# An attention score ring, token experts in array tiles, and one-hots marked two half taps ahead

**Profile.** The page is one execution under the profiler, slowest core; times in us unless marked ns, Lnnn a source line. Parts: engine busy times, 40 slices in busy tenths (PEclk is TensorE's granted clock), DMA queues, the critical chain, the costliest instruction groups (busy, mean ns, idle before and its releaser), DMA issues. The chain is left out here.

```text
span 21045.3 us, 382676 instructions
## 1 busy us (share of the span) xinstructions
PE 17006.5 (81%) x151985; PEld 12267.5 (58%) x151985; DVE 14265.1 (68%) x26618; ACT 4534.2 (22%) x7052; POOL 6836.6 (32%) x6489
## 2 busy tenths in 40 slices
PE   0777777699789898898988989889898668987585
PEld 0554555433378778787786877868778334443262
DVE  1666666622378878788787887878878388888213
ACT  0555555422210100101001011010110212221212
POOL 0000000000056656566565665656656100000000
PEclk9888888899899999999999999999999689988555
DMA  6000000000022222122221222212212000000000
GB/s 24 2 2 2 2 2 2 3 0 0 12 50 59 50 54 62 47 60 52 53 63 43 61 53 53 63 44 61 55 51 62 15 3 0 0 0 1 6 0 12
DMA packets 617331, 621.50 MB, mean 30 GB/s; under 512 B 412090, under 2 KB 513955, under 8 KB 615019
## 3 DMA queue, kind: packets, MB, share of 16 engines
q0 software_dynamic: 262144, 516.30, 9.2%
q1 hardware_dynamic: 353462, 81.59, 3.3%
HBM read 567.50 MB, written 29.95 MB: 28 GB/s over the span
## 5 line engine op out<-in xcount | busy, mean ns | idle before, releaser
L1805 PE MATMUL def_selected_ps<-def_parts,def_onehot 128*128 128x192 bf16 (+2 forms) x104448 | 7684.9, 238 | 1135.1 <-DVE def_onehot L2012 1067.0
L1805 PEld LDWEIGHTS def_selected_ps<-def_parts,def_onehot 128*128 128x128 bf16 x104448 | 7447.3, 102 | 1451.3 <-DVE def_onehot L2012 1246.6
L2012 DVE TENSOR_SCALAR def_onehot<-def_spread_rows,def_q_of 128x512 bf16<-128x512 f16 x8712 | 2648.1, 374 | 482.6 <-ACT def_spread_rows L1921 335.8
L1921 ACT ACTIVATE def_spread_rows<-def_spread_ps 128x512 f16<-128x512 f32 x1089 | 650.0, 597 | 9237.6 <-PE def_spread_ps L1789 9226.3
L1692 POOL DMA_INDIRECT def_patches<-def2a_table,def_index x1920 | 2058.1, 1072 | 1228.3 <-DVE def_stage L2062 630.2
L1692 POOL DMA_INDIRECT def_patches<-def2b_table,def_index x1920 | 2086.0, 1086 | 1064.4 <-issue 631.7
L1048 PE MATMUL attn_probs_ps<-ident,attn_probs 128*128 128x128 f32 x8192 | 1190.2, 292 | 509.7 <-ACT attn_probs_t L1123 465.7
L2485 DVE SCALAR_TENSOR_TENSOR lin_depthwise<-lin_wide,lin_depth,lin_depthwise 128x1024 f32<-128x1024 f32 x1152 | 1480.3, 1285 | 41.3
L2025 DVE TENSOR_TENSOR def_products<-def_selected_ps,def_share 128x768 f32<-128x768 f32 (+2 forms) x1088 | 870.6, 800 | 885.7 <-PE def_selected_ps L1805 864.0
L1048 PEld LDWEIGHTS attn_probs_ps<-ident,attn_probs 128*128 128x128 f32 x8192 | 948.8, 149 | 882.5 <-ACT attn_probs L1115 771.2
L1191 DVE CUSTOM_DVE_ANT_0 attn_logits<-attn_scores,attn_bias 128x1024 f32<-128x1024 f32 x1024 | 1252.7, 1225 | 225.7 <-PE attn_scores L1037 206.7
(11 more groups left out here) (369 smaller groups left out, 19688.3 us busy)
## 6 DMA issues: line engine op xcount, KB each, us to landing
def_patches<-def2a_table,def_index POOLq DMA_INDIRECT x1920
def_patches<-def2b_table,def_index POOLq DMA_INDIRECT x1920
def_patches<-def1a_table,def_index POOLq DMA_INDIRECT x896
def_patches<-def1b_table,def_index POOLq DMA_INDIRECT x896
attn_bias<-bias_table SPq DMA_DIRECT2D x128, 60.0 KB
def2a_table<-def_stage SPq DMA_DIRECT2D x32, 192.0 KB
def_raw<-def2a_table SPq DMA_DIRECT2D x8, 768.0 KB
def2b_table<-def_stage SPq DMA_DIRECT2D x32, 192.0 KB
```

The lines of the kernel that those rows point to most:

```text
L1805: last = nc.tensor.matmul(selected_ps[:, slot, j * s.spacing:j * s.spacing + s.patch], onehot[:, slot, q, j * P:j * P + P], parts[:, v.whi ...
L2012: last = v_.tensor_scalar(onehot[:, slot, q, :], spread_rows[:, slot, :], q_of[:, q:q + 1], None, ALU.is_equal)
```

**Timings so far.**

| what | value |
|---|---|
| median of 3 runs | 21036.72 us |
| the profiled execution | 21047.15 us |
| its span in the trace | 21045.3 us |
| TensorE matmul busy, whole span | 17006.5 us (81%) |
| VectorE / ScalarE / GpSimd busy | 14265.1 (68%) / 4534.2 (22%) / 6836.6 (32%) us |

**Task.**

```python
# layer 0, mixer: attention over all 1,024 pixels of an image, 8 heads of 8 channels
attn = einsum('bhnd,bhmd->bhnm', qn, kn) * scale + bias      # normalised q and k, position bias
attn = softmax(attn, axis=-1)
out  = einsum('bhnm,bhmd->bhnd', attn, v)                    # then a block projection with its bias
# layer 0, experts: 8 experts of 256 hidden units, top 2 of each pixel (token)
y = sum_e weight[token, e] * (gelu(norm(token) @ W1[e] + b1[e]) @ W2[e] + b2[e])
# layer 1, mixer: deformable depthwise convolutions (3x3, 5x5, 7x7 taps), for every tap and pixel
sampled = v00*(1-wy)*(1-wx) + v01*(1-wy)*wx + v10*wy*(1-wx) + v11*wy*wx   # at a learned offset
out = einsum('bckhw,ck->bchw', sampled, w)
```

**Modification.** Three parts, one for each stage.

- Attention: the transposes go through a ring of three PSUM banks of half a unit each in place of one buffer of two halves. The order on TensorE is score i + 1, transposes i, values; it was transposes i, score i + 2, values. The row sums come out of the values' matmul, by columns of ones in the values, and no longer out of the exponent's accumulator; the result is turned back, divided by pixel, turned again and projected, with the bias as a 65th row of the projection.
- Token experts: the router runs for all 16 images ahead of the experts. A unit is an expert and half an image: two matmuls of 64 rows each, at rows 0 to 63 and 64 to 127 of the array, give the two hidden chunks; two matmuls of 64 columns each, at columns 0 to 63 and 64 to 127, give two sums of the second layer, which are added at the end. The expert weights are spread by one bf16 matmul with three parts of each weight in 24 rows. Everything is two units deep.
- Deformable stage: of the eight 128x512 blocks of a one-hot, VectorE marks six, and ScalarE makes two as Relu(1 - |x - q|). Marks are made two half taps ahead: VectorE waits for selection h, marks h + 2 in the buffer that is now free, and then takes h.

```diff
...
+EXPERT_PARTS = 3
+PART_ROWS = EXPERT_PARTS * EXPERTS
+UNITS = 2 * EXPERTS
...
+def route_all_tokens(k, name, p, parts):
...
+            turn(0)
+            for b in range(B):
+                if b + 1 < B:
+                    turn(b + 1)
...
+                pe.wait_ge(*tokens_ready.at(b + 1))
                 for j in range(TILES):
-                    last = nc.tensor.matmul(logits[:, j, :], tokens[0:C, j * P:j * P + P], p["wr"][:],
+                    last = nc.tensor.matmul(logits[:, b * TILES + j, :], tokens[:, b % 2, j * P:j * P + P], p["wr"][:],
                                             start=True, stop=True)
                 last.then_inc(logits_ready.sem, 1)
...
+            dve.wait_ge(*logits_ready.at(B))
+            then(v.tensor_tensor(logit[:], logits[:], p["br"][:].to_broadcast(shape), ALU.add))
...
+            then(v.tensor_copy(parts[:, :, 0, :], weights[:]))
+            then(v.tensor_tensor(weights[:], weights[:], parts[:, :, 0, :], ALU.subtract))
+            then(v.tensor_copy(parts[:, :, 1, :], weights[:]))
+            then(v.tensor_tensor(parts[:, :, 2, :], weights[:], parts[:, :, 1, :], ALU.subtract))
...
+RETURN_AFTER = 3
+TURN_AFTER = 11
...
+def mix_for_tokens(k, name, p, parts):
...
+        by_part = k.sbuf(ctx, f"{name}_by_part", [PART_ROWS, 2, N], BF16)
+        act_out = k.sbuf(ctx, f"{name}_act_out", [P, 4, 2, HALF])
+        mixed = k.sbuf(ctx, f"{name}_mixed", [P, 2, HALF])
+        hid = k.psum(ctx, f"{name}_hid", [P, 2, 2, HALF])
+        spread_ps = k.psum(ctx, f"{name}_spread_ps", [P, 2, HALF])
+        mixed_ps = k.psum(ctx, f"{name}_mixed_ps", [P, 2, HALF])
...
+            def hide(b, n):
+                e, half = divmod(n, 2)
+                if n < 2:
+                    pe.wait_ge(*tokens_ready.at(2 * b + half + 1))
+                if b and RETURN_AFTER < n <= RETURN_AFTER + 2:
+                    pe.wait_ge(*added.at(2 * (b - 1) + half + 1))
+                elif b + 1 < B and TURN_AFTER < n <= TURN_AFTER + 2:
+                    pe.wait_ge(*tokens_ready.at(2 * (b + 1) + half + 1))
+                elif unit(b, n) >= 2:
+                    pe.wait_ge(*gelu_done.at(unit(b, n) - 1))
+                for chunk in range(2):
+                    rows = slice(chunk * C, chunk * C + C)
+                    last = nc.tensor.matmul(hid[:, half, chunk, :], p["w1"][rows, e, :],
+                                            tokens[rows, b % 2, half * HALF:half * HALF + HALF], start=True, stop=True)
+                last.then_inc(hidden_ready.sem, 1)
+            def spread(b, n):
+                e, half = divmod(n, 2)
+                if unit(b, n) >= 2:
+                    pe.wait_ge(*weighted.at(unit(b, n) - 1))
+                nc.tensor.matmul(spread_ps[:, half, :], p["pick"][:, e, :],
+                                 by_part[:, b % 2, half * HALF:half * HALF + HALF],
+                                 start=True, stop=True).then_inc(spread_ready.sem, 1)
+            def mix(b, n):
+                e, half = divmod(n, 2)
+                if e == 0:
+                    if b:
+                        pe.wait_ge(*mixed_copied.at(2 * (b - 1) + half + 1))
+                    for part in range(EXPERT_PARTS):
+                        nc.tensor.matmul(mixed_ps[0:C, half, :], p["b2"][:, part, :],
+                                         by_part[:, b % 2, half * HALF:half * HALF + HALF],
+                                         start=(part == 0), stop=False)
+                pe.wait_ge(*weighted.at(unit(b, n) + 1))
+                for chunk in range(2):
+                    last = nc.tensor.matmul(mixed_ps[chunk * C:chunk * C + C, half, :], p["w2"][:, 2 * e + chunk, :],
+                                            act_out[:, n % 4, chunk, :], start=(e == 0 and chunk == 1),
+                                            stop=(e == EXPERTS - 1))
+                last.then_inc(mixed_ready.sem, 1)
+            turn(0)
+            hide(0, 0)
+            hide(0, 1)
+            spread(0, 0)
+            for b in range(B):
+                for n in range(UNITS):
+                    if n + 2 < UNITS:
+                        hide(b, n + 2)
+                        if n + 2 == RETURN_AFTER and b:
+                            give_back(b - 1)
+                        if n + 2 == TURN_AFTER and b + 1 < B:
+                            turn(b + 1)
+                    elif b + 1 < B:
+                        hide(b + 1, n + 2 - UNITS)
+                    if n:
+                        mix(b, n - 1)
+                    elif b:
+                        mix(b - 1, UNITS - 1)
+                    if n + 1 < UNITS:
+                        spread(b, n + 1)
+                    elif b + 1 < B:
+                        spread(b + 1, 0)
+            mix(B - 1, UNITS - 1)
+            give_back(B - 1)
...
+            take_tokens(0)
+            for b in range(B):
+                for n in range(UNITS):
+                    e, half = divmod(n, 2)
+                    act.wait_ge(*hidden_ready.at(unit(b, n) + 1))
+                    if unit(b, n) >= 4:
+                        act.wait_ge(*mixed_ready.at(unit(b, n) - 3))
+                    for chunk in range(2):
+                        last = nc.scalar.activation(act_out[:, n % 4, chunk, :], hid[:, half, chunk, :], ACT.Gelu,
+                                                    bias=p["b1"][:, 2 * e + chunk:2 * e + chunk + 1])
+                    last.then_inc(gelu_done.sem, 1)
+                    if b and n < 2:
+                        take_mixed(b - 1, n)
+                    if n == TURN_AFTER and b + 1 < B:
+                        take_tokens(b + 1)
...
+            for b in range(B):
+                for n in range(UNITS):
+                    half = n % 2
+                    dve.wait_ge(*spread_ready.at(unit(b, n) + 1))
+                    dve.wait_ge(*gelu_done.at(unit(b, n) + 1))
+                    now = act_out[:, n % 4, :, :]
+                    nc.vector.tensor_tensor(now, now, spread_ps[:, half:half + 1, :].to_broadcast([P, 2, HALF]),
+                                            ALU.mult).then_inc(weighted.sem, 1)
+                    if b and n == RETURN_AFTER - 1:
+                        add_back(b - 1)
...
+                for g in range(2):
+                    last = nc.vector.memset(value[:, :, g * GROUP:g * GROUP + GROUP, 2 * DIM + g:2 * DIM + g + 1], 1.0)
...
-        probs_ps = k.psum(ctx, f"{name}_probs_ps", [P, N])
-        out_ps = k.psum(ctx, f"{name}_out_ps", [P, N])
+        probs_ps = k.psum(ctx, f"{name}_probs_ps", [P, 3, HALF])
+        out_ps = k.psum(ctx, f"{name}_out_ps", [P, HALF])
...
                     pe.wait_ge(*probs_ready.now(b, i + 1))
-                    for half, taken in enumerate((left_taken, right_taken)):
-                        if i:
-                            pe.wait_ge(*taken.now(b, i))
-                        for m in range(half * TILES // 2, (half + 1) * TILES // 2):
-                            last = nc.tensor.transpose(probs_ps[:, m * P:m * P + P], probs[:, i % 2, m * P:m * P + P],
+                    for half in range(2):
+                        n = 2 * i + half
+                        if n >= 3:
+                            left = n % 2
+                            pe.wait_ge(*(left_taken if left else right_taken).now(b, (n - 3) // 2 + 1))
+                        for m in range(TILES // 2):
+                            at = (half * TILES // 2 + m) * P
+                            last = nc.tensor.transpose(probs_ps[:, n % 3, m * P:m * P + P], probs[:, i % 2, at:at + P],
                                                        c["ident"][:])
...
                 score(1)
                 for i in range(units):
+                    if 0 < i and i + 1 < units:
+                        score(i + 1)
                     turn(i)
-                    if i + 2 < units:
-                        score(i + 2)
                     if i >= GROUP and i % GROUP < 2:
                         weigh(i // GROUP - 1, i % GROUP)
-                weigh(units // GROUP - 1, 0)
-                pe.wait_ge(*spread_ready.now(b))
+                for half in range(2):
+                    weigh(units // GROUP - 1, half)
+                pe.wait_ge(*out_taken.now(b))
                 k.settle(pe)
                 for j in range(TILES):
-                    last = nc.tensor.transpose(inverse_ps[:, j * P:j * P + P],
-                                               spread[:, j].rearrange("p l x -> p (l x)"), c["ident"][:])
-                last.then_inc(inverse_turned.sem, 1)
-                weigh(units // GROUP - 1, 1)
+                    last = nc.tensor.transpose(lanes_ps[:, j * P:j * P + P], out_by_lane[:, j * P:j * P + P],
+                                               c["ident"][:])
+                last.then_inc(lanes_turned.sem, 1)
+                pe.wait_ge(*pixels_ready.now(b))
+                k.settle(pe)
+                for j in range(TILES):
```

(89 more changed lines are left out.)

397 lines of the change are left out of this document (204 added, 193 removed).

**Forecast.** TensorE was taken as nearest to full in all three stages; savings of 950 (deformable), 700 (token experts) and 200 us (attention) sum to 1850 us, thus 19190 us. With possible clock gain, it predicted 19150 us, range 18750 to 19650 us.

**After the run.** The edit saved 3.6% of the run time.

The changed kernel takes 20316.36 us (median; 20273.2 to 20337.72, 4 runs) against 21035.82 us of the kernel before (4 runs): a ratio of 0.9644, with a 95% interval of 0.9607 to 0.968. It is 720 us faster, where 1890 us had been forecast.

The account below looks back on a forecast made before the run.

Parts of the forecast that it names:

- nearly all of that wait should go: Deformable stage: marking two half taps ahead removes most of TensorE's 1067 us wait for one-hots; 950 us counted.
- a higher granted clock in a fuller stage: Deformable stage: a granted clock above 0.94, as the stage gets fuller, could give 100 us more.
- a stall at the change of convolution: Deformable stage: some saving comes back where rows are needed a half tap earlier; no separate size, within the 950 us count.
- strongest case on the other side: Deformable stage: ScalarE's three operations end last before all 1088 selections, adding 2500 us, about 22600 us; slower by over 1%: 0.02.
- Token experts: 700 us forecast: Token experts: halved layers (530 us) and bf16 spreading (about 220 us), against some 50 us for the router; 700 us counted.
- if row tiles do too, both layers halve: Token experts: if row tiles run side by side as column tiles do, the first and second layers halve, saving 530 us.
- The router was priced at 50 us: Token experts: the router, now alone in front of the experts, costs some 50 us.
- Attention: 200 us forecast: Attention: the ring removes the copy wait, saving 0.15 to 0.2 us per unit, 1024 times, plus a little at image's end.
- the loop through bias, exponent, transposes and copy: Attention: these operations still form a loop over two units, with 0.15 to 0.2 us saved per unit expected.
- The direction: Whole kernel: faster by over 1%, chance 0.97; within 1%, 0.01; slower by over 1%, 0.02.

**Why the prediction was wrong.**

**The main cause.** The forecast said that marking two half taps ahead would free TensorE of nearly all of its 1067 us of waiting for one-hots in the deformable stage, and counted 950 us. The wait did go, and the stage did not get shorter (10703 us before, 10729 us after). The step that failed is "nearly all of that wait should go" as a saving: it treated the one-hot wait as TensorE's only one. With two buffers, a mark two half taps ahead can only be written when the current selection is over. So the change puts a wait for that selection into ScalarE's queue, ahead of the staging, the image layout and the offsets that TensorE needs next. TensorE's waits for ScalarE grew by 518 us and its other waits for VectorE by 574 us, which is the 1067 us again. The part on ScalarE is shown: putting those helpers ahead of ScalarE's one-hot blocks, with nothing else changed, took the kernel from 20316 to 19658 us. Putting the deformable stage back to its old form left 20301 us. From there either half of its change gained alone: marking two ahead with all blocks on VectorE took 20057 us, and two blocks on ScalarE with marks one half tap ahead 20100 us. Together they gave nothing, until the order in ScalarE's queue was mended. The Trainium skill says on its page "PSUM — Partial Sum Buffer", section "Engine vs sequencer instructions", that "ScalarE/VectorE/GpSimdE queues are strict FIFO". By that rule, the traces agree: the copy of the next image started at 6329.90 us, right behind the Relu, and not at 6327.48 us when the selection ended, and it ran during the selection once it stood ahead.

**What stayed out even so.** With the helpers first the deformable stage took 10070 us, some 630 us less than before the change, where 950 us had been counted. Some 320 us stay out. TensorE's waits for VectorE other than for one-hots were 161 us before the change, 734.5 us after it and 731.5 us with the helpers first. VectorE taking a result before it marks the next one-hots, in place of after, did not shorten them: the kernel took 19600 us against 19658 us, and the intervals of the two ratios overlap. What makes these waits stays open.

**What the waits cost besides.** The forecast offered 100 us from a higher granted clock in a fuller stage. The clock went the other way, 0.94 before to 0.93 after, and the stage was no fuller: TensorE was busy for 88% of it in both kernels. With the helpers first it was busy for 92% at a clock of 0.95, and its busy time in the stage fell from 9431 to 9246 us. So 185 of the 658 us are shorter busy time for the same matmuls, which goes with the higher clock, and 473 us are the waits themselves. The condition of the forecast, a fuller stage, was not met.

**The rows that moved a half tap.** The forecast named a stall at the change of convolution, where the rows are needed a half tap earlier, and put it within the some 100 us between the wait and the 950 us. This term was far too small: TensorE's waits for what prepares the next convolution grew by some 600 us, most of them for ScalarE. By the starts of the selections, a visit of the smallest convolution (8 half taps) grew from 53.7 to 70.7 us for the first image of a pair and from 67.5 to 78.0 us for the second, 220 us in all over 8 pairs; the waits that grew are for the next convolution's image, offsets and staging. The rows themselves cost only 20 us. The visits of the largest convolution fell from 409.2 to 392.5 and from 412.3 to 403.2 us, 206 us in all, and those of the middle one stayed (178.0 to 177.4, 211.2 to 211.9 us). The loss in the small visits is again the order in ScalarE's queue: with the helpers first they took 54.8 and 69.2 us, within 2 us of what they took before the change, and the visits of the middle and the largest convolution fell to 163.3 and 198.0, and to 380.1 and some 390 us.

**ScalarE's extra work as the danger.** The forecast's strongest case on the other side was that ScalarE's three operations end last before every selection. They did not: TensorE waited 2 us in all for them. It priced them as work in front of the one-hots, and the cost lay in what had to queue behind them.

**Token experts: 700 us forecast, 607 us measured.** The step "if row tiles do too, both layers halve" held in its mechanism and was somewhat large in size: the layers lost 444 us and not 530, the spreading 180 us and not 220. The router was priced at 50 us. From the second normalisation's start to the first hidden matmul the stage took 172.5 us, where it took 64.9 us before, and TensorE had a granted clock of 0.50 in the router's stretch. Against these 108 us, some 52 us of TensorE's work beside the layers and the spreading left the stretch of the experts (its busy time fell by 676 us there, of which 624 are theirs), so the router's price was about right. Waits gave a little: from the first expert to the last, TensorE was busy for 1427.93 of 1522 us before and for 752.32 of 812 us after, so its idle time fell from 94 to 60 us.

**Attention: 200 us forecast, 176 us measured.** The ring removed the wait for the left half's copy (465.7 us), and the wait for the exponent grew from 44.0 to 377.2 us, so the loop through bias, exponent, transposes and copy holds TensorE, as forecast. A unit lost 0.12 us (2.64 to 2.52 us), less than the 0.15 to 0.2 forecast; that is 126 us over 1024 units, and by subtraction the remaining 50 us came at the images' starts and ends.

**The direction** was right (0.9644 with an interval up to 0.968), the size was not: 1850 us were summed, of which two terms held within 15% and the largest, 950 us, was worth nothing.

**What to carry to other kernels.**

A producer that works further ahead with the same number of buffers must wait for the present consumer before it writes. Ask what stands behind that wait in its queue, and put the work that others wait for ahead of it: here this one order was worth 659 us, and it decided whether two one-hot blocks, moved to an engine that was mostly idle (ScalarE was busy for 11% of the stage), gained 399 us or cost 259 us. And when a large wait is to go, sum all waits of the limiting engine before and after by name, since the next ones may already stand behind it.

**What the runs showed of the hardware.**

After waits TensorE was granted the lower clock, and its matmuls took longer. In the changed kernel TensorE waited 3.28 us for the staged image; the selection of 96 matmuls of 64 columns that followed took 4.78 us, at a granted clock of 0.58 (1.00 is 2.4 GHz, 0.50 is 1.2 GHz). Then it waited 5.69 us for the narrow image, and the six matmuls behind that took 4.62 us, at 0.59. With the helpers ahead of ScalarE's blocks the selection of the same shape took 2.97 us and the six matmuls 2.76 us, both at 1.00. Ahead of both stretches, where a pair of images ends, TensorE had been at or near the lower level in both kernels (0.54 and 0.50). In the changed kernel it had come back from there (0.87 from 6326.0 to 6330.6 us) before the wait of 3.28 us, and the selection behind the wait was at the lower level again for most of its time. Over the trace of the changed kernel the convolutions of the wide and the narrow image took 618 and 660 ns a record on average, with 74.4 and 108.0 us of waiting in front of them (by shape):

```profile
L1852 PE MATMUL def_front<-def_wide,def_off_w 128*98 128x512 f32 x1792 | 839.2, 618 | 74.4 <-ACT def_wide L1969 74.4
...
L1852 PE MATMUL def_front<-def_narrow,def_off_w 128*50 128x512 f32 x640 | 324.2, 660 | 108.0 <-ACT def_narrow L1969 108.0
```

Before the change and with the helpers first, the wide image had no such wait and its matmuls took 593 ns, and the narrow one had 14.9 and 29.0 us of waiting and took 612 and 618 ns. The Trainium skill's page "TensorE: Matmul & The Clock Gate", section "HAM oscillation — how this bites in real kernels", tells of a kernel whose idle gaps put the engine on the lower clock again and again. The rows above agree with it.

Between these two kernels, a wait taken from TensorE in the deformable stage was worth about 1.4 times its length (658 us of the stage for 473 us of waits). This is no fixed price: the kernel before had 1260 us of waits in the stage and 9442 us of busy time, and the changed kernel more waits (1297 us) with no more busy time (9431 us).
